# Early-fusion block with eight experts: unrolled expert tiles, weights by DMA into seven slots, two banks each for turned rows and down results

## The chip, the core and the metric

The kernel runs on one core of one Trainium2 chip. The metric is the device time of one execution in microseconds (us), the median of several runs. Lower is better. The engines are TensorE (PE in the profile, its weight loads PEld), VectorE (DVE), ScalarE (ACT), GpSimd (POOL) and SyncE (SP). A "q" behind an engine's name is its sequencer.

## The reference

Patches of four images become 64 tokens each, a class token and 512 text tokens are put beside them (577 rows of 128 numbers per image, 2308 in all), then comes an attention layer with 8 heads, and then a layer of 8 experts. The change touches the experts only:

```python
def _L0_ffn_ref(x, Ws, bs, W1, b1, W2, b2):
    xt = x.reshape(-1, Dd)
    logits = xt @ Ws + bs
    probs = jax.nn.softmax(logits, axis=-1)
    prob_max = jnp.max(probs, axis=-1)
    routes = jnp.argmax(probs, axis=-1)
    onehot = jax.nn.one_hot(routes, W1.shape[0], dtype=xt.dtype)
    def expert_ffn(w1, bb1, w2, bb2):
        h = jax.nn.gelu(xt @ w1 + bb1, approximate=False)
        return h @ w2 + bb2
    y = jax.vmap(expert_ffn)(W1, b1, W2, b2)
    out = jnp.einsum('te,etd->td', onehot, y)
    return (out * prob_max[:, None]).reshape(Bb, Ss, Dd)
...
h = h + _L0_ffn_ref(_layernorm(h, axis=-1), L0_ffn_Ws, L0_ffn_bs, L0_ffn_W1, L0_ffn_b1, L0_ffn_W2, L0_ffn_b2)
```

D = 128, the hidden width is 512, all in float32. Each row goes through the one expert that its router picks.

## The kernel before

Up to about 510 us the kernel computes patches and attention, head by head, with an order written out in the code. Beside it the router places each row in a DRAM table, `by_expert`, sorted by expert in regions of whole tiles. Behind attention DVE works out from the counts which expert each of the SORTED = 25 tiles of 128 rows has (`exi`) and where its rows start (`basei`), and then the expert tiles run. A stored row (ROW = 132 numbers) holds the 128 values, mean, reciprocal deviation, the router's probability (PBEST) and the token's number (TOKEN).

For tile i:

- `load_tiles` (L305 on) on SP, ACT and POOL reads the start from `basei` into a register (L312) and issues the load of 66 KB of rows (L313). SP has 17 of these loads, ACT and POOL 4 each. `loads` ties them to semaphores in groups.
- `normalise_rows` (L974, DVE) normalises the rows into `xf`; `turn_rows` (L1224, PE) transposes them into bank Q; `evacuate_turned` (L526, ACT) copies them to `fT`.
- `expert_weights` (L994, DVE) reads the tile's expert into a register (L971) and copies the expert's first matrix and both biases, WB = 644 columns, from the resident `W1S` (in `stage`) to one of UN = 3 slots `w1` (in `xT_all`).
- `up` (L1231, PE) does four matmuls (eight passes in the trace) into bank i mod 3 of `SL`; `gelu` (L532, ACT) applies the activation to each quarter with its bias, into `hidT`.
- `down` (L1241, PE) reads the expert too (L1220) and does four matmuls with the second matrix from the resident `W2S`, accumulated in bank O.
- `keep_bias` (L990, DVE) copies the second bias away from the slot; `down` on DVE adds it to bank O (L981), copies the token number to `idx` (L982), and scales by PBEST and adds the row (L984), into `yo`.
- POOL writes `yo` with an indirect DMA to the output rows (L688). DVE's sum of tile i waits for the write of tile i - 3 (`out_done`).

Each engine's order comes from `expert_tiles` (L293): tiles 0 to 5 are written out, tiles 6 to 20 stand in a loop of five turns with three tiles each, where addresses come from registers, and tiles 21 to 24 are written out again. In turn i PE does `turn_rows(i+3)`, `up(i+2)`, `down(i)`; ACT `gelu(i+1)`, `evacuate_turned(i+3)`; DVE `normalise_rows(i+4)`, `keep_bias(i+2)`, `expert_weights(i+3)` and `down(i)`. The transpose of tile i + 3 waits until ACT has taken tile i + 2 out of Q, and a down waits for the DVE sum of the tile before (`yb_done`), since Q and O are one bank each. A weights copy waits for the gelu of the tile whose slot it takes.

Of the kernel before, what the change touches and what calls it, by code (L numbers as in the profile page):

```python
# [13 lines left out]
P = 128  # L14


def early_fusion_kernel(
# [34 lines left out]
    LOOPED = (SORTED - AHEAD) // UN  # L52
# [44 lines left out]
    with ExitStack() as ctx:  # L97
# [6 lines left out]
        def sem(name):  # L104
# [86 lines left out]
        idx = sb("idx", [P, UN], U32)  # L191
# [35 lines left out]
        regions = [*slots, Q, O]  # L227
        LG = (NT + 1) * P
# [5 lines left out]
        settled_pool = sem("settled_pool")  # L234
# [43 lines left out]
        sp_rows_in = [sem(f"sp_rows_in{k}") for k in range(len(SP_LOADS))]  # L278
        act_rows_in = [sem(f"act_rows_in{k}") for k in range(len(ACT_LOADS))]
        pool_rows_in = [sem(f"pool_rows_in{k}") for k in range(len(POOL_LOADS))]  # L280
        loads = [*zip(SP_LOADS, sp_rows_in), *zip(ACT_LOADS, act_rows_in), *zip(POOL_LOADS, pool_rows_in)]
        assert sorted(i for group, _ in loads for i in group) == list(range(SORTED))
        b1_turned, b1_ready, gelu_loaded = sem("b1_turned"), sem("b1_ready"), sem("gelu_loaded")
        bias2_ready = sem("bias2_ready")
        w1_ready, xf_ready, f_turned, fT_ready, up_done, gelu_done, down_done, yb_done, yo_ready = (sem(n) for n in (
            "w1_ready", "xf_ready", "f_turned", "fT_ready", "up_done", "gelu_done", "down_done", "yb_done", "yo_ready"))
# [6 lines left out]
        def expert_tiles(eng):  # L293


            for i in range(2 * UN):
                yield i, i % UN, i // UN
            with eng.Fori(2, LOOPED) as u:
                at_u = eng.snap(u * UN)
                for s in range(UN):  # L300
                    yield at_u + s, s, u
            for i in range(LOOPED * UN, SORTED):
                yield i, i % UN, i // UN

        def load_tiles(eng, groups, loaded):  # L305
# [4 lines left out]
            for group, done in zip(groups, loaded):  # L310
                for i in group:
                    base = eng.value_load(basei[0:1, i:i + 1], min_val=0, max_val=BLANK)  # L312
                    eng.dma_start(sorted_in[:, i, :], by_expert[bass.ds(base, P), :]).then_inc(done, 16)  # L313

        def later(i, n):

            return not isinstance(i, int) or i + n < SORTED

        @block.sync
        def _(sp):
# [38 lines left out]
            load_tiles(sp, SP_LOADS, sp_rows_in)  # L361
# [3 lines left out]
        def _(act):  # L365
# [158 lines left out]
            def evacuate_turned(i, s):  # L524
                act.wait_ge(f_turned, i + 1)
                nc.scalar.activation(fT[:, s, :], Q[:, 0:P], ACT.Copy).then_inc(fT_ready, 1)  # L526

            def gelu(i, s):

                act.wait_ge(up_done, i + 1)  # L530
                for c in range(NF):
                    last = nc.scalar.activation(hidT[:, s, c * P:(c + 1) * P], SL[:, s, c * P:(c + 1) * P], ACT.Gelu,  # L532
                                                bias=w1[:, s, FF + c:FF + c + 1])
                last.then_inc(gelu_done, 1)

            load_tiles(act, ACT_LOADS, act_rows_in)
            evacuate_turned(0, 0)
            evacuate_turned(1, 1)
            gelu(0, 0)
            evacuate_turned(2, 2)  # L540
            for i, s, _ in expert_tiles(act):
                if later(i, 1):
                    gelu(i + 1, (s + 1) % UN)
                if later(i, 3):
                    evacuate_turned(i + 3, (s + 3) % UN)
# [3 lines left out]
        def _(pool):  # L549
            n_step = [0]  # L550

            def settle_pool():


                pool.sem_inc(settled_pool)

# [126 lines left out]
            load_tiles(pool, POOL_LOADS, pool_rows_in)  # L683
            for i, s, _ in expert_tiles(pool):

                pool.wait_ge(yo_ready, i + 1)
                settle_pool()
                nc.gpsimd.indirect_dma_start(  # L688
                    out=out_rows, out_offset=bass.IndirectOffsetOnAxis(ap=idx[:, s:s + 1], axis=0),
                    in_=yo[:, s, :], in_offset=None, bounds_check=TOKENS - 1, oob_is_err=False)\  # L690
                    .then_inc(out_done[s], 16)
# [5 lines left out]
        def _(dve):  # L697
# [266 lines left out]
            dve.wait_ge(experts_ready, 1)  # L964
            dve.wait_ge(ld_experts, 16 * 4)

            def row_of(i, c, n):
                return sorted_in[:, bass.ds(i, 1), c:c + n].rearrange("p a c -> p (a c)")

            def expert(i):  # L970
# [319 lines left out]
```

## Time and profile before

| | |
|---|---|
| median of 3 runs | 606.36 us (606.12 to 608.35) |
| profiled execution, its own time | 607.82 us |
| its span | 605.9 us |
| busy: PE, PEld, DVE, ACT, POOL | 546.0, 501.9, 435.1, 363.3, 171.3 us |
| expert tiles, from first row load issue to last output write issue | 528.4 to 599.9 us |
| DMA over the span | 37.18 MB, mean 61 GB/s |

The span is what the profiler recorded on the core; the execution's own time is a little longer. Busy times are shares of the whole span, and the expert tiles are its last eighth. Times in rows are us from the span's start, unless marked ns.

### The profile page before, as it was taken

The numbers are of one execution on the slowest core, as the hardware profiler recorded it, in microseconds if no ns is written. First come the engines' busy times: TensorE is split into PE (matmuls) and PEld (weight loads), VectorE is DVE, ScalarE is ACT, GpSimd is POOL, SyncE is SP. The second block draws the span as 40 slices with busy tenths as digits, with TensorE's granted clock in tenths as the row PEclk, the third lists the DMA queues.
The fourth block names the chain that finished last, engine by engine and source line by source line (L and its number), as shares of the span: only waits on it lengthen the run. The fifth ranks groups of instructions, "written<-read, shape, count | busy, mean of one in ns | idle before, by whom it ended". The sixth has DMA issues, their size and how long they took to land. (4 is left out here: it accounts for less than half of the span.)

```text
span 605.9 us, 13177 instructions
## 1 busy us (share of the span) xinstructions
PE 546.0 (90%) x4058; PEld 501.9 (83%) x4059; DVE 435.1 (72%) x1258; ACT 363.3 (60%) x852; POOL 171.3 (28%) x396
## 2 busy tenths in 40 slices
PE   3897699999999999999999999999999996188983
PEld 3895469999989998998999999999999995077882
DVE  2412677988978988888798897878888885356662
ACT  3103457766767767777676776677767763145551
POOL 3101000023133223223223323313332334524333
PEclk9556899999999999999999999999999998579998
DMA  9809499510110110110011011011101100031000
GB/s 265 186 2 308 104 276 273 136 36 6 37 40 6 36 41 5 35 40 20 22 40 41 2 39 40 3 40 41 27 15 38 41 6 7 16 98 35 20 25 6
DMA packets 38298, 37.18 MB, mean 61 GB/s; under 512 B 2965, under 2 KB 32383, under 8 KB 38108
## 3 DMA queue, kind: packets, MB, share of 16 engines
q1 hardware_dynamic: 33820, 32.07, 21.4%
q0 software_dynamic: 1728, 3.02, 1.7%
q10 hardware_dynamic: 2688, 1.32, 0.9%
q8 instruction: 32, 0.52, 0.3%
q14 instruction: 30, 0.25, 0.1%
HBM read 12.90 MB, written 13.60 MB: 44 GB/s over the span
## 5 line engine op out<-in xcount | busy, mean ns | idle before, releaser
L1159 PE MATMUL O<-V,stage 128*128 128x128 f32 (+1 forms) x1600 | 205.9, 276 | 0.8 <-DVE y_row L830 0.8
L1159 PEld LDWEIGHTS O<-V,stage 128*128 128x128 f32 (+1 forms) x1600 | 191.1, 192 | 2.2 <-issue 1.8
L457 ACT ACTIVATE stage<-PT 128x640 f32<-128x640 f32 x160 | 112.1, 700 | 22.6 <-PE PT L1145 21.8
L449 ACT ACTIVATE prob<-stage,rmax 128x577 f32<-128x577 f32 x160 | 123.6, 772 | 3.3 <-DVE rmax L812 2.3
L805 DVE TENSOR_SCALAR stage<-SL 128x577 f32<-128x577 f32 x160 | 119.7, 748 | 4.7 <-PE SL L1134 4.4
L812 DVE CUSTOM_DVE_ANT_0 stage<-SL,stage 128x577 f32<-128x577 f32 x160 | 120.6, 753 | 1.1
L1134 PE MATMUL SL<-KHL,QS 128*128 128x290 f32 x320 | 117.1, 380 | 4.4 <-issue 4.3
L1145 PE MATMUL PT<-ident,prob 128*128 128x128 f32 (+1 forms) x800 | 115.3, 275 | 0.9
L830 DVE SCALAR_TENSOR_TENSOR y_row<-O,rden,y_row 128x128 f32<-128x128 f32 x160 | 56.1, 351 | 63.5 <-PE O L1159 57.7
L1145 PEld LDWEIGHTS PT<-ident,prob 128*128 128x128 f32 (+1 forms) x800 | 93.0, 142 | 3.3 <-issue 3.3
L1134 PE MATMUL SL<-KHL,QX 128*128 128x290 f32 x320 | 90.9, 298 | 0.0
L1134 PEld LDWEIGHTS SL<-KHL,QS 128*128 128x128 f32 x320 | 61.0, 191 | 15.9 <-issue 9.7
L609 POOL TENSOR_TENSOR spread<-stat,eps 128x1 f32<-128x1 f32 x40 | 7.6, 190 | 221.1 <-DVE stat L846 221.1
L1134 PEld LDWEIGHTS SL<-KHL,QX 128*128 128x128 f32 x320 | 61.2, 191 | 8.2 <-issue 7.4
L441 ACT ACTIVATE V<-Q 128x512 f32<-128x512 f32 x33 | 19.7, 598 | 48.9 <-PE Q L1113 48.9
L532 ACT ACTIVATE V<-SL,xT_all 128x128 f32<-128x128 f32 x100 | 28.5, 368 | 22.3 <-PE SL L1231 22.3
L427 ACT ACTIVATE QS<-Q 64x512 fp32r<-64x512 f32 x40 | 23.7, 593 | 22.3 <-PE Q L1104 21.8
L688 POOL DMA_INDIRECT out_dram<-y_row,idx x25 | 24.9, 995 | 42.0 <-DVE y_row L984 41.2
L1231 PE MATMUL SL<-y_row,xT_all 128*128 128x128 f32 x200 | 30.6, 300 | 5.7 <-DVE xT_all L994 3.9
L1113 PE MATMUL Q<-VO,xT_all 128*128 128x512 f32 x66 | 34.7, 607 | 0.0
L1231 PEld LDWEIGHTS SL<-y_row,xT_all 128*128 128x128 f32 x200 | 26.3, 205 | 9.6 <-DVE xT_all L994 8.4
L419 ACT ACTIVATE KHL<-Q 64x290 fp32r<-64x290 f32 (+1 forms) x48 | 19.5, 407 | 21.0 <-PE Q L1099 20.4
(162 smaller groups left out, 701.1 us busy)
## 6 DMA issues: line engine op xcount, KB each, us to landing
QX<-QS SPq DMA_DIRECT2D x40, 256.0 KB, 3.7
rows_by_expert<-blank SPq DMA_DIRECT2D x8, 1254.0 KB, 13.6
stage<-in_x_dram SPq DMA_DIRECT2D x12, 196.0 KB
stage<-in_L_ffn_W_dram SPq DMA_DIRECT2D x1, 2048.0 KB, 8.6
stage<-in_L_tok_W_dram SPq DMA_DIRECT2D x1, 1176.0 KB, 5.3
V<-rows_by_expert SPq DMA_DIRECT2D x17, 66.0 KB, 1.9
h_row<-in_txt_dram ACTq DMA_DIRECT2D x4, 256.0 KB, 12.7
V<-in_L_attn_Wv_dram SPq DMA_DIRECT2D x1, 512.0 KB, 6.7
```

The source lines that it names most:

```text
L449: nc.scalar.activation(prob[:, g % 2, :], score[:, g % 2, :], ACT.Exp, bias=rmax[:, g % 2:g % 2 + 1], scale=-1.0, accum_out=den[:, g % 4:g ...
L457: nc.scalar.activation(pT[:, g % 2, :], PTf[:, 0:NT * P], ACT.Copy).then_inc(pt_evac, 1)
L532: last = nc.scalar.activation(hidT[:, s, c * P:(c + 1) * P], SL[:, s, c * P:(c + 1) * P], ACT.Gelu, bias=w1[:, s, FF + c:FF + c + 1])
L688: nc.gpsimd.indirect_dma_start(out=out_rows, out_offset=bass.IndirectOffsetOnAxis(ap=idx[:, s:s + 1], axis=0), in_=yo[:, s, :], in_offset= ...
L805: nc.vector.tensor_scalar(zero_mark[:, :], slots[g % 2][:, AT:AT + S], 0.0, -1e9 * K ** 0.5, ALU.is_equal, ALU.mult).then_inc(z_done, 1)
L812: nc.vector.tensor_tensor_reduce(score[:, g % 2, :], slots[g % 2][:, AT:AT + S], zero_mark[:, :], -(K ** -0.5), 3e38, ALU.add, ALU.min, rm ...
L830: nc.vector.scalar_tensor_tensor(out=y_row[:, r, :], in0=O[:, 0:D], scalar=rden[:, g % 4:g % 4 + 1], in1=y_row[:, r, :], op0=ALU.mult, op1 ...
L1113: last = nc.tensor.matmul(to[:, :], xT_all[:, b, t * P:(t + 1) * P], VO[:, c * 512:(c + 1) * 512], start=True, stop=True)
L1134: last = nc.tensor.matmul(slots[g % 2][:, AT + a:AT + z], query[:, r % 2, h, :], KHL[b % 2][:, h, a:z], start=(part == 0), stop=(part == 1))
L1145: last = nc.tensor.transpose(PTf[0:n, t * P:(t + 1) * P], prob[:, g % 2, t * P:t * P + n], ident[:, :])
L1159: last = nc.tensor.matmul(O[:, 0:D], pT[0:n, g % 2, t * P:(t + 1) * P], Vt[b % 2][0:n, t, h * D:(h + 1) * D], start=(t == 0), stop=(t == NX))
L1231: last = nc.tensor.matmul(SL[:, s, c * P:(c + 1) * P], w1[:, s, c * P:(c + 1) * P], fT[:, s, :], start=True, stop=True)
```

## The change

The loop over tiles goes: all 25 tiles are written out on every engine, so `idx`, `expert_tiles`, `later` and `settle_pool` go too, and rows and token numbers are read in place (POOL's write takes the token number from `sorted_in`). The DVE copy of the weights goes. SP issues a DMA from `W1S` to one of HELD = 7 slots, in `V1`, the attention's second value buffer. The slot keeps its biases until the tile's DVE sum, so `keep_bias` goes, and weights i wait for the sum of tile i - 7. Turned rows alternate between Q and a bank of PT, down results between O and the other bank of PT; a down waits for the sum two tiles back. ACT loads the rows of tiles 1 and 5, POOL of 2, 3, 4, 6, 7 and 8, SP of 0 and, between its weight loads, 9 to 24. Every row load has its own semaphore.

```diff
-    LOOPED = (SORTED - AHEAD) // UN
+    HELD = 7
...
-        xf, fT, yo, bias2 = (y_flat[:, n * UN * D:(n + 1) * UN * D].rearrange("p (s d) -> p s d", s=UN)
-                             for n in range(4))
-        w1 = xT_all[:, :, :].rearrange("p b n -> p (b n)")[:, 0:UN * WB].rearrange("p (s f) -> p s f", s=UN)
+        xf, fT, yo = (y_flat[:, n * UN * D:(n + 1) * UN * D].rearrange("p (s d) -> p s d", s=UN)
+                      for n in range(3))
+        w1 = V1[:, 0:HELD * WB].rearrange("p (s f) -> p s f", s=HELD)
...
+        turned = Q[:, 0:P], PT[:, 1, 0:P]
+        downs = O[:, 0:D], PT[:, 0, 0:D]
...
-        SP_LOADS = [[0], [1], [2, 3], [4, 6], [8, 10, 12, 14, 16, 18, *range(20, SORTED)]]
-        ACT_LOADS = [[5], [7, 11, 19]]
-        POOL_LOADS = [[9, 13, 15, 17]]
+        ACT_LOADS = [1, 5]
+        POOL_LOADS = [2, 3, 4, 6, 7, 8]
...
+        def load_rows(eng, i):
+
+            base = eng.value_load(basei[0:1, i:i + 1], min_val=0, max_val=BLANK)
+            eng.dma_start(sorted_in[:, i, :], by_expert[bass.ds(base, P), :]).then_inc(rows_in[i], 16)
...
-            load_tiles(sp, SP_LOADS, sp_rows_in)
+
+            def load_weights(i):
+                if i >= HELD:
+                    sp.wait_ge(yb_done, i - HELD + 1)
+                e = sp.value_load(exi[0:1, i:i + 1], min_val=0, max_val=E - 1)
+                sp.dma_start(w1[:, i % HELD, :], W1S[:, bass.ds(e * WB, WB)]).then_inc(w1_in[i % HELD], 16)
+
+            await_rows(sp)
+            load_rows(sp, 0)
+            sp.wait_ge(experts_ready, 1)
+            sp.wait_ge(b1_ready, 1)
+            sp.wait_ge(pv_done, LAST)
+            for i in range(HELD):
+                load_weights(i)
+            for i in range(HELD, SORTED):
+                if i + 2 < SORTED:
+                    load_rows(sp, i + 2)
+                load_weights(i)
...
+            for i in range(SORTED):
                 pool.wait_ge(yo_ready, i + 1)
-                settle_pool()
                 nc.gpsimd.indirect_dma_start(
...
+            def normalise_rows(i):
+                dve.wait_ge(rows_in[i], 16)
+                if i >= UN:
+                    dve.wait_ge(f_turned, i - UN + 1)
+                nc.vector.tensor_scalar(xf[:, i % UN, :], sorted_in[:, i, 0:D], sorted_in[:, i, MEAN:MEAN + 1],
+                                        sorted_in[:, i, RSTD:RSTD + 1], ALU.subtract, ALU.mult).then_inc(xf_ready, 1)
+
+            def down(i):
                 dve.wait_ge(down_done, i + 1)
...
+                if i >= UN:
+                    dve.wait_ge(out_done[i % UN], 16 * (i // UN))
+                nc.vector.tensor_tensor(yo[:, i % UN, :], downs[i % 2], w1[:, i % HELD, FF + NF:WB], ALU.add)\
+                    .then_inc(yb_done, 1)
+                dve.wait_ge(yb_done, i + 1)
...
-            def expert_weights(i, s):
-
-                nc.vector.tensor_copy(w1[:, s, :], W1S[:, bass.ds(expert(i) * WB, WB)]).then_inc(w1_ready, 1)
...
+            for i in range(SORTED):
+                if i + AHEAD < SORTED:
+                    normalise_rows(i + AHEAD)
+                down(i)
...
+            def turn_rows(i):
                 pe.wait_ge(xf_ready, i + 1)
...
+                if i >= 2:
+                    pe.wait_ge(fT_ready, i - 1)
+                nc.tensor.transpose(turned[i % 2], xf[:, i % UN, :], ident[:, :]).then_inc(f_turned, 1)
+
+            def up(i):
+
+                pe.wait_ge(w1_in[i % HELD], 16 * (i // HELD + 1))
                 pe.wait_ge(fT_ready, i + 1)
...
+            def down(i):
+                e = pe.value_load(exi[0:1, i:i + 1], min_val=0, max_val=E - 1)
                 pe.wait_ge(gelu_done, i + 1)
...
+                if i >= 2:
+                    pe.wait_ge(yb_done, i - 1)
```

DVE before, one tile inside the loop. ISA and REGISTER_ALU rows are register steps, L971 reads the expert, L994 is the weights copy from `stage` to `w1` in `xT_all`:

```order
L974 ISA [waits f_turned]
L974 ISA
L974 TENSOR_SCALAR y_row<-V 128x128
L990 COPY y_row<-xT_all 128x128 [waits w1_ready]
L971 ISA [waits bias2_ready,gelu_done]
L971 TENSOR_LOAD exi
L971 ISA x2
L994 ISA
L994 COPY xT_all<-stage 128x644
L981 TENSOR_TENSOR y_row<-O,y_row 128x128 [waits out_done1,down_done]
L982 ISA
L982 COPY idx<-V 128x1
```

DVE after the change, two tiles in the middle (L959 normalises, L966 adds the bias, L969 scales):

```order
L959 TENSOR_SCALAR y_row<-V 128x128 [waits f_turned,rows_in13]
L966 TENSOR_TENSOR y_row<-PT,V 128x128 [waits out_done0,down_done]
L969 SCALAR_TENSOR_TENSOR y_row<-y_row,V 128x128 [waits yb_done]
L959 TENSOR_SCALAR y_row<-V 128x128 [waits f_turned,rows_in14]
L966 TENSOR_TENSOR y_row<-O,V 128x128 [waits out_done1,down_done]
L969 SCALAR_TENSOR_TENSOR y_row<-y_row,V 128x128 [waits yb_done]
```

Of a tile's five operations and its register steps three operations are left, and the sum now reads O and PT in turn.

SP before, at the end of its stream, two of its 17 row loads (L312 reads the start, L313 loads):

```order
L312 TENSOR_LOAD basei
L312 ISA x2
L313 ISA
L313 DMA V<-rows_by_expert 128x132
L312 TENSOR_LOAD basei
L312 ISA x2
L313 ISA
L313 DMA V<-rows_by_expert 128x132
```

SP after the change, from weights 6 to weights 7 and on (L296 and L297 load rows, L343 reads the expert, L344 loads weights from `stage` to `V1`):

```order
L343 TENSOR_LOAD exi
L343 ISA x2
L344 ISA
L344 DMA V1<-stage 128x644
L296 TENSOR_LOAD basei
L296 ISA x2
L297 ISA
L297 DMA V<-rows_by_expert 128x132
L343 TENSOR_LOAD exi [waits yb_done]
L343 ISA x2
L344 ISA
L344 DMA V1<-stage 128x644
```

SP's last DMAs were row loads without a wait between them; now each pair of a row load and a weight load has a wait for DVE's sum in its middle, 16 times, and two weight loads follow alone.

## Rows read from the trace of the kernel before

**Rows 1.** Stretches: start:end, length, busy us (instructions) per engine, PEclk, DMA share, GB/s
```profile
530.00:538.00 8.00, 5.24 (x21) 4.24 (x21) 3.62 (x11) 2.18 (x9) 1.63 (x3) 0.50 0.48 119
549.00:591.00 42.00, 37.72 (x285) 33.73 (x286) 27.60 (x102) 22.94 (x82) 15.70 (x16) 1.00 0.07 22
```

**Rows 2.** Timeline of PE: start, us, operation, [idle before, releaser]
```profile
532.38 2.05 PE L1231 MATMUL SL<-y_row,xT_all 128*128 128x128 f32 x8 [1.02 <-ACT y_row L526]
...
539.26 1.06 PE L1241 MATMUL O<-stage,V 128*128 x8
540.16 0.27 PE L1224 MATMUL Q<-ident,y_row 128*128 128x128 f32 x1
...
542.05 0.27 PE L1224 MATMUL Q<-ident,y_row 128*128 128x128 f32 x1
...
549.92 1.16 PE L1231 MATMUL SL<-y_row,xT_all 128*128 128x128 f32 x8 [0.56 <-DVE xT_all L994]
...
591.60 1.16 PE L1231 MATMUL SL<-y_row,xT_all 128*128 128x128 f32 x8
```

**Rows 3.** Who waited for whom, 549 to 591 us: total us, times, longest
```profile
DVE xT_all L994 <- issue: 8.5, 17, 0.7
...
PE SL L1231 <- DVE xT_all L994: 3.9, 8, 0.6
```

**Rows 4.** Timeline of DVE, one tile in the loop
```profile
554.05 0.50 DVE L994 COPY xT_all<-stage 128x644 f32 x1 [0.66 <-issue]
554.46 0.28 DVE L981 TENSOR_TENSOR y_row<-O,y_row 128x128 f32<-128x128 f32 x1
...
555.00 0.35 DVE L984 SCALAR_TENSOR_TENSOR y_row<-y_row,V 128x128 f32<-128x128 f32 x1 [0.19 <-DVE idx L982]
555.31 0.35 DVE L974 TENSOR_SCALAR y_row<-V 128x128 f32 x1
...
556.27 0.50 DVE L994 COPY xT_all<-stage 128x644 f32 x1 [0.48 <-issue]
```

**Rows 5.** Timeline of an early output write and of the last tile
```profile
543.91 1.00 POOL L688 DMA_INDIRECT out_dram<-y_row,idx  x1 [0.81 <-issue]
...
596.11 1.15 PE L1241 MATMUL O<-stage,V 128*128 x8 [0.65 <-DVE idx L982]
...
597.69 0.35 DVE L984 SCALAR_TENSOR_TENSOR y_row<-y_row,V 128x128 f32<-128x128 f32 x1
598.91 0.97 POOL L688 DMA_INDIRECT out_dram<-y_row,idx  x1 [0.84 <-DVE y_row L984]
```

**Rows 6.** Chain that ended last, SP's last two row loads: start, us, what
```profile
544.28 0.27 SPq L312
545.00 0.34 SPq L313
545.38 0.34 SPq L312
```

**Rows 7.** The tile QX (queries exchanged, SBUF to SBUF): issue ns min/median/max; landing
```profile
L351 SPq DMA_DIRECT2D QX<-QS x20: 461/462/769, 68.4 to 475.9; - x20
...
L352 SPq DMA_DIRECT2D QX<-QS x20: 472/597/599, 69.0 to 476.4; - x20
...
DMA to landing us min/median/max: 3.1/3.7/5.5
```

**Rows 8.** Stretches: two query parts; row loads alone; output writes alone
```profile
457.00:459.50 2.50, 2.50 (x24) 2.48 (x22) 2.23 (x6) 2.11 (x6) 0.00 (x0) 1.00 0.85 210
534.00:536.00 2.00, 1.54 (x8) 1.17 (x7) 0.97 (x5) 1.31 (x5) 0.00 (x0) 0.50 0.27 71
556.00:558.00 2.00, 2.00 (x18) 1.87 (x17) 1.44 (x6) 1.22 (x5) 0.97 (x1) 1.00 0.10 33
```

**Rows 9.** DMA issues of the page: KB each, median us to landing
```profile
out_dram<-y_row,idx POOLq DMA_INDIRECT x25, 2.2
...
V<-rows_by_expert POOLq DMA_DIRECT2D x4, 66.0 KB, 2.7
```

**Rows 10.** Line 357, the writes of blank rows: issue ns min/median/max
```profile
L357 SPq DMA_DIRECT2D rows_by_expert<-blank x8: 617/4468/5246, 69.6 to 99.8; - x8
```

More of the change, by code:

```diff
@@ L272, in early_fusion_kernel @@
         rows_out = [sem(f"rows_out{t}") for t in range(NT)]
[L275 to L282 removed]
+        ACT_LOADS = [1, 5]
+        POOL_LOADS = [2, 3, 4, 6, 7, 8]
+        rows_in = [sem(f"rows_in{i}") for i in range(SORTED)]
+        w1_in = [sem(f"w1_in{s}") for s in range(HELD)]
         b1_turned, b1_ready, gelu_loaded = sem("b1_turned"), sem("b1_ready"), sem("gelu_loaded")
[L284 to L286 removed]
+        xf_ready, f_turned, fT_ready, up_done, gelu_done, down_done, yb_done, yo_ready = (sem(n) for n in (
+            "xf_ready", "f_turned", "fT_ready", "up_done", "gelu_done", "down_done", "yb_done", "yo_ready"))
         out_done = [sem(f"out_done{s}") for s in range(UN)]
@@ L290, in early_fusion_kernel, with await_rows @@
         block = ctx.enter_context(nc.Block())
[L293 to L305, printed above, removed]
+        def await_rows(eng):
             eng.wait_ge(bases_ready, 1)
@@ L309, in load_tiles @@
                 eng.wait_ge(rows_out[t], 16 * (1 + len(range(t, TILES, NT))))
[L310 to L317, printed above, removed]
+        def load_rows(eng, i):
+            base = eng.value_load(basei[0:1, i:i + 1], min_val=0, max_val=BLANK)
+            eng.dma_start(sorted_in[:, i, :], by_expert[bass.ds(base, P), :]).then_inc(rows_in[i], 16)
         @block.sync
@@ L987, in keep_bias @@
-            def keep_bias(i, s):
-                dve.wait_ge(w1_ready, i + 1)
-                nc.vector.tensor_copy(bias2[:, s, :], w1[:, s, FF + NF:WB]).then_inc(bias2_ready, 1)
-            def expert_weights(i, s):
-                nc.vector.tensor_copy(w1[:, s, :], W1S[:, bass.ds(expert(i) * WB, WB)]).then_inc(w1_ready, 1)
-            dve.wait_ge(b1_ready, 1)
-            def wait_loads(first, end):
-                for group, loaded in loads:
-                    if first <= group[0] < end:
-                        dve.wait_ge(loaded, 16 * len(group))
@@ L1026, in _ @@
+            for i in range(AHEAD):
+                normalise_rows(i)
+            for i in range(SORTED):
+                if i + AHEAD < SORTED:
+                    normalise_rows(i + AHEAD)
+                down(i)
         @block.tensor
@@ L1244, in down @@
                 last.then_inc(down_done, 1)
-            turn_rows(0, 0)
-            up(0, 0)
-            turn_rows(1, 1)
-            up(1, 1)
-            turn_rows(2, 2)
-            for i, s, _ in expert_tiles(pe):
-                if later(i, 3):
-                    pe.wait_ge(fT_ready, i + 3)
-                    turn_rows(i + 3, (s + 3) % UN)
-                if later(i, 2):
-                    up(i + 2, (s + 2) % UN)
-                down(i, s)
+            turn_rows(0)
+            up(0)
+            turn_rows(1)
+            up(1)
+            turn_rows(2)
+            for i in range(SORTED):
+                if i + 3 < SORTED:
+                    turn_rows(i + 3)
+                if i + 2 < SORTED:
+                    up(i + 2)
+                down(i)
 _INS = ['x', 'txt', 'L0_tok_W', 'L0_tok_b', 'L0_tok_class_token', 'L0_tok_pos_embed', 'L0_attn_Wq', 'L0_attn_Wk',
```

103 lines of the change are left out of this document (28 added, 75 removed).

## The prediction

> **What bounds the kernel now.** I read the table of stretches first. The change touches only the expert tiles, from 528 us to the end; all ahead of it is the same program. In the cold stretch TensorE has a granted clock of 0.50 (1.2 GHz), in the long one 1.00 (2.4 GHz) and is 37.7 of 42 us busy [rows 1]. That looks like a TensorE bound, but the timeline says otherwise. Where nothing holds it back, one transpose stands 1.89 us behind the one before (540.16 to 542.05). Later, the matmuls into the hidden bank run from 549.92 (tile 7) to 591.60 (tile 24): 17 tiles in 41.68 us, 2.45 us each [rows 2]. So some 0.56 us a tile is lost. The waits name the loser: TensorE waits for DVE's copy of the weights, and ahead of that copy DVE stands 17 times, 8.5 us in total, with "issue", that is, waiting for nothing but its own register work [rows 3]. The DVE timeline shows it: copy, sum, scaling and normalising follow each other without a wait for another engine, and the next copy is 2.22 us behind the last [rows 4]. DVE's stream of instructions, with its value loads and address arithmetic, sets the pace; TensorE is next, 0.56 us below.
>
> **The change, part by part.**
>
> *DVE.* Per tile go the weights copy (0.50), the value load and register steps ahead of it (the 0.48 of idle), the bias copy, the index copy and the loop's address steps. What stays is the normalising (0.35), the sum (0.28) and the scaling (0.35) [rows 4], 0.98 us and a short semaphore wait that the index copy covered: about 1.2 us, hidden under any pace that follows. The second bank for turned rows and for down results takes away the wait of a down for the sum before it, 0.65 us each for the last two tiles [rows 5]; in the middle it only gives slack.
>
> *TensorE.* The work per tile is the same, so its floor is 1.89 us.
>
> *POOL.* Output writes stay, one a tile, 0.97 to 1.00 us each, and one that nobody held back came 0.81 us behind the end of the one before [rows 5]. Its floor is 1.78 us, just below TensorE's. The dropped semaphore step I cost at nothing, since that floor is hidden; if TensorE's cover were gone, POOL would bound at 1.8.
>
> *SP.* Here the new work lies. Today SP issues 17 row loads and is done by 546.5. One costs a value load, register steps and the issue: 1.10 us from one value load to the next (544.28 to 545.38), 0.72 of it ahead of the issue and 0.34 in it [rows 6]. After the change SP issues one row load, seven weight loads, and then in turn a row load and a weight load for tiles 7 to 22, then two weight loads. Each weight load waits for the sum of the tile seven back; behind that wait stand the next row load and the next weights. Its issue is not in the trace. Row loads give 0.34 from below; the exchange of queries, 256 KB in each of two parts, gives 0.46 and 0.60 [rows 6, 7]. Weights are 322 KB, so I take 0.46, the lone one of these, since the 0.60 stands right behind another. A pair then costs 1.10 + 1.22 = 2.32 us, more than TensorE's 1.89. From below it is 2.20, from above 2.46.
>
> *The DMA engines.* The two query parts, 512 KB, filled 0.85 of 2.5 us: 2.12 us, 247 GB/s. Weights of 329,728 bytes then take 1.33 us of all 16 engines. A row load takes 0.30 (0.27 of a window at one per 1.1 us), an output write 0.20 [rows 8]. That makes 1.83 us a tile, below 1.89: carried, barely. A query part lands 3.1 us after its issue at the least, 3.7 in the median of both [rows 7]; the first of each pair has the way to itself, so with 66 KB more I take 3.4 for weights, and 4.4 as an upper end for company in the queue.
>
> The Trainium skill's page "DMA: Bandwidth & Descriptors", section "Anatomy of one DMA — SWDGE (gpsimd) path", fits a DMA as about 2.0 us plus its bytes at 436 GB/s, which is 2.8 us for weights and would take 0.6 us off the delay below; the 3.1 of the smaller query part speaks against it.
>
> **The sum.** *Start.* SP issues row 0 at 528.4 as now, and the first weights 1.1 us later at 529.6. Landing at 3.4 puts the first up at 533.0 against 532.38 [rows 2]: +0.6, and all of the cold part shifts with it, the down of tile 0 from 539.26 to 539.9 and the up of tile 3 from 540.3 to 540.9. The six other first loads are issued every 1.2 us and drain at 1.33 plus the row loads beside them; the fourth stands at about 538, ahead of its use. Bounds: 0, if weights land like a row load of POOL's queue, 2.7 [rows 9], and +1.6 with a landing of 4.4.
>
> *By TensorE alone.* The last up starts at 540.9 + 21 x 1.89 = 580.6 in place of 591.60: -11.0. Behind it, the write of the last tile is 7.3 us away today (598.91). The three last downs draw together (0.9 apart), but three writes must then pass POOL 1.78 apart: 1.0 to the down of tile 22, 2.8 from a down to its write [rows 5], 3.6 for two more writes: 7.4. Nothing is gained there. The tail from the last write to the end, 7.0 us, is not touched. Result: -10.9.
>
> *By SP.* The sum of tile 0 is done some 1.4 us behind its down's start, 541.3. Weights 7 are issued 0.72 later and land at 545.4. Fifteen pairs on, weights 22 land at 545.4 + 15 x 2.32 = 580.2; TensorE would want them at 540.9 + 19 x 1.89 = 576.8. So the slack of 3 us is used up at tile 14, TensorE then goes at SP's 2.32, and the end comes 3.4 us later. Tiles 23 and 24 have no row load before them, and TensorE follows at 1.89. Sum: -11.0 + 3.4 = **-7.6 us**.
>
> Against the profiled execution's 607.82 us (span 605.9) that is 600.2. The median of the runs shown, 606.36, lies 1.5 below that execution, so I put the forecast at **598.8 us**. A measurement of this kernel tells 0.5%, 3 us, from no change.
>
> **The rivals.**
>
> *TensorE is the bound* (SP's pair is nearer 2.0, or its lag never catches the slack): -11.0, 595.4. For it: four tiles of slack at the start, and a pair of 2.2 costs only 1.6. Against it: the measured 1.10 of a lone row load.
>
> *Output writes come home late.* DVE's sum of tile i waits until the write of tile i-3 has landed. A round is 2.2 from issue to landing [rows 9], 0.75 for sum and scaling, 0.9 from DVE's end to POOL's start (597.69 + 0.35 to 598.91) [rows 5], 3.9 in all, for three tiles: room up to 5.7. If a write waits behind two weight loads in its engines' queues, 2 x 1.33 more, the round is 6.6, 2.2 a tile from tile 3 on: 20 x 0.3 = 6.2 of the 11.0 lost, -4.8, 601.6. Against: only one weight load is issued per 2.3 us, so two seldom stand ahead.
> The Trainium skill's "DMA: Bandwidth & Descriptors", section "Queues, rings and completion order", says that an engine changes queue only after a whole packet of some 9 to 17 descriptors; by that a write would wait for a weight load's whole share, which speaks for this rival.
>
> *The gain is eaten by the weights' way.* From an up to the up five tiles on lie 2.4 (down and sum), 0.8 (SP) and the landing L: 5 paces = 3.2 + L. Today's 2.45 comes back at L = 9.0, and the time is about 606. Query parts landed at 5.5 at worst [rows 7], beside the blank writes.
>
> *Slower: the queues fill and SP's issue blocks.* The writes of blank rows did that: 4.47 us in the median for an issue [rows 10]. With 25 weights in the engines from 529.6, the last up can't be ahead of 529.6 + 25 x (w + 0.5), w being the engines' time for weights. With w = 1.33 that is 575, no bound. It passes today's end by 3 us once w is 2.1 us, 157 GB/s; at w = 2.4 the last up comes at 602, +10.5, 616.9. Against: the pair of query parts moved at 247 GB/s on the same way, SBUF to SBUF.
>
> **How the numbers follow.** SP as the bound 0.48, TensorE 0.24, late output writes 0.12, gain eaten 0.10, slower 0.06. The predicted time is that of the first, 598.8. Its own range is -9.4 (pair of 2.20) to -4.5 (2.46 and a landing 1.0 longer), 597.0 to 601.9. The range takes in TensorE's case with no late start (-11.6, 594.8) and the late writes: 594.8 to 603.0; outside lie the two last cases, 0.16. Faster by over 0.5% is the sum of the first three, 0.84; within 0.5% 0.10; slower 0.06.
>
> **What would show it.** Right: DVE under 1.3 us busy a tile; the DMA share about 0.8 from 542 on; weight issues of about 0.46 and pairs at 2.3; tiles at 1.89 until about 14, then 2.3 with the ups waiting for a DMA into V1. Wrong: ups that never wait for weights (TensorE's case); DVE's sum waiting for an output write (late writes); weights landing after 5 us or more; issues of several us on SP. A first up later than 534.6 would break the start term.

## The result and the profile after

The changed kernel takes 599.88 us in the median (598.92 to 600.41), the kernel before in the same runs 607.18. The ratio is 0.9875, with a 95% interval of 0.9853 to 0.9896: 7.3 us faster. The forecast was 598.8 with a range of 594.8 to 603.0. It stood on a median of 606.36 for the kernel before, which came out 0.8 higher here. The profiled execution of the changed kernel took 600.37 us, its span is 598.8, 7.1 under that of before.

Stretches of the changed kernel, with the columns of [rows 1]:

```profile
530.00:538.00 8.00, 6.51 (x27) 5.77 (x28) 0.69 (x2) 3.01 (x12) 1.89 (x4) 0.50 0.85 299
540.00:556.00 16.00, 16.00 (x145) 16.00 (x145) 7.98 (x27) 10.74 (x41) 7.85 (x8) 1.00 0.53 177
556.00:584.00 28.00, 24.25 (x203) 22.80 (x202) 10.52 (x36) 16.09 (x60) 11.64 (x12) 1.00 0.55 187
```

From 540 to 556 us TensorE is busy all the time; from 556 to 584 it is idle for 3.8 of 28 us. DVE has fallen from 0.66 of the time [rows 1] to 0.5 and less, and the DMA engines, at 0.07 before, work more than half of it. The timeline of PE, to be set beside [rows 2]:

```profile
530.78 2.07 PE L1185 MATMUL SL<-y_row,V 128*128 128x128 f32 x8 [0.87 <-DMA V<-stage]
...
538.09 1.90 PE L1195 MATMUL O<-stage,V 128*128 x8
...
539.94 1.06 PE L1185 MATMUL SL<-y_row,V 128*128 128x128 f32 x8
...
557.00 1.06 PE L1185 MATMUL SL<-y_row,V 128*128 128x128 f32 x8
...
559.73 1.16 PE L1185 MATMUL SL<-y_row,V 128*128 128x128 f32 x8 [0.67 <-DMA V<-stage]
...
570.07 1.16 PE L1185 MATMUL SL<-y_row,V 128*128 128x128 f32 x8 [1.73 <-DMA V<-stage]
...
575.33 1.16 PE L1185 MATMUL SL<-y_row,V 128*128 128x128 f32 x8 [0.80 <-DMA V<-stage]
...
585.28 1.06 PE L1185 MATMUL SL<-y_row,V 128*128 128x128 f32 x8
```

L1185 is `up`, the first product of a tile. That of tile 3 starts at 539.94, that of tile 12 at 557.00: nine tiles at 1.90 us, the pace of TensorE when nothing holds it back (its floor). Then the ups wait for a DMA into the slots, at tile 13 first, at 17 most, at 19 again. From tile 3 to tile 24 it is 45.34 us, against 51.33 before (540.27 to 591.60) and 39.8 at the floor. So 5.5 us are lost to weights that come late. SP's queue shows why (start and length of each issue):

```profile
541.02 0.51 SPq L344 DMA_DIRECT2D V<-stage  x1
542.28 0.35 SPq L297 DMA_DIRECT2D V<-rows_by_expert  x1
543.48 0.51 SPq L344 DMA_DIRECT2D V<-stage  x1
...
576.04 0.50 SPq L344 DMA_DIRECT2D V<-stage  x1
577.30 0.35 SPq L297 DMA_DIRECT2D V<-rows_by_expert  x1
578.63 2.96 SPq L344 DMA_DIRECT2D V<-stage  x3
```

The weights of tile 7 are issued at 541.02, those of tile 22 at 578.63: 15 pairs in 37.6 us, 2.51 each, while TensorE needs a tile's weights every 1.9. What a pair consists of, from the lines that read the expert, load the weights and read a row start (ns min/median/max; landing is the time from an issue to the semaphore that tells the data is there, here for the weights):

```profile
L343 SPq TENSOR_LOAD <-exi x25: 266/380/566, 527.4 to 580.4; - x25
...
L344 SPq DMA_DIRECT2D V<-stage x25: 493/500/552, 528.1 to 581.1; - x25
...
DMA to landing us min/median/max: 2.5/2.7/4.5
...
L296 SPq TENSOR_LOAD <-basei x17: 263/267/482, 525.9 to 576.6; - x17
```

A value load took 0.27 before [rows 6]. Here the load of the expert takes 0.38 in the median, that of the row start still 0.27; the issue takes 0.50 where a row load's takes 0.35; and a landing varies from 2.5 to 4.5 us.

### The profile page after: what moved, and what is told of

Its sections match the earlier page's. It is cut to its first block and busy times, and to the rows that moved or that the text cites. A ratio compares the mean times of both kernels' runs of the same rounds, so it can differ in the third digit from the quotient of the medians.

```text
span 598.8 us, 12876 instructions
## 1 busy us (share of the span) xinstructions
PE 541.2 (90%) x4058; PEld 500.7 (84%) x4058; DVE 417.3 (70%) x1182; ACT 362.2 (60%) x852; POOL 171.7 (29%) x398
## 5 line engine op out<-in xcount | busy, mean ns | idle before, releaser
L527 ACT ACTIVATE V<-SL,V 128x128 f32<-128x128 f32 x100 | 28.5, 368 | 18.4 <-PE SL L1185 18.4
L1185 PE MATMUL SL<-y_row,V 128*128 128x128 f32 x200 | 29.8, 297 | 4.8 <-DMA V<-stage 4.1
L679 POOL DMA_INDIRECT out_dram<-y_row,V x25 | 24.3, 974 | 33.9 <-DVE y_row L969 32.9
L1185 PEld LDWEIGHTS SL<-y_row,V 128*128 128x128 f32 x200 | 26.7, 208 | 6.7 <-DMA V<-stage 5.1
```

What stands on the lines that cost most here:

```text
L527: last = nc.scalar.activation(hidT[:, i % UN, c * P:(c + 1) * P], SL[:, i % UN, c * P:(c + 1) * P], ACT.Gelu, bias=w1[:, i % HELD, FF + c: ...
L679: nc.gpsimd.indirect_dma_start(out=out_rows, in_=yo[:, i % UN, :], in_offset=None, bounds_check=TOKENS - 1, oob_is_err=False, out_offset=b ...
L1185: last = nc.tensor.matmul(SL[:, i % UN, c * P:(c + 1) * P], w1[:, i % HELD, c * P:(c + 1) * P], fT[:, i % UN, :], start=True, stop=True)
```

## The experiments

Each chip has its own level, so every kernel was timed against the kernel before on the same chip; the ratio is what compares across groups. "3 to 24" is the time from the up of tile 3 to that of tile 24 in the trace, and "cold" that from the first up to the up of tile 3.

| kernel | median us | before us | ratio (95%) | 3 to 24 | cold |
|---|---|---|---|---|---|
| before | 607.18 | 607.18 | 1 | 51.3 | 7.9 |
| changed | 599.88 | 607.18 | 0.9875 (0.9853 to 0.9896) | 45.3 | 9.2 |
| e1 row loads off SP | 595.85 | 608.35 | 0.9800 (0.9772 to 0.9828) | 40.0 | 9.1 |
| e2 unrolled, DVE copy | 594.82 | 608.35 | 0.9790 (0.9759 to 0.9821) | 40.5 | 7.2 |
| e3 one bank each | 600.65 | 608.35 | 0.9879 (0.9849 to 0.9909) | 45.0 | 7.3 |
| e4 changed again | 600.00 | 608.35 | 0.9858 (0.9828 to 0.9888) | 45.4 | 8.1 |
| e5 unroll only | 600.19 | 609.44 | 0.9860 (0.9822 to 0.9898) | 40.7 | 9.3 |
| e6 half weights | 600.84 | 609.44 | 0.9856 (0.9827 to 0.9886) | 44.1 | 9.2 |
| e7 four slots | 622.03 | 609.44 | 1.0231 (1.0159 to 1.0303) | 64.6 | 7.4 |
| e8 extra load on SP | 611.35 | 609.44 | 1.0033 (1.0014 to 1.0051) | 54.7 | 7.6 |
| e9 e2 and warm | 595.04 | 608.05 | 0.9784 (0.9760 to 0.9808) | 40.5 | 8.1 |
| e10 code shifted | 601.61 | 608.05 | 0.9910 (0.9880 to 0.9939) | 45.5 | 9.0 |
| e11 changed and warm | 600.05 | 608.05 | 0.9870 (0.9845 to 0.9894) | 45.0 | 8.0 |
| e12 e2 again | 594.59 | 608.05 | 0.9784 (0.9762 to 0.9805) | 40.5 | 7.0 |

### Who makes the weights late: SP or the DMA engines

**e1_rows_off_sp.**

```diff
-        POOL_LOADS = [2, 3, 4, 6, 7, 8]
+        POOL_LOADS = [2, 3, 4, 6, 7, 8, 9, 10, 11, 12, 13, 14]
...
+            for i in (15, 16, 17):
+                load_rows(sp, i)
             for i in range(HELD, SORTED):
-                if i + 2 < SORTED:
-                    load_rows(sp, i + 2)
                 load_weights(i)
+                if i % 2 == 1 and 18 + (i - HELD) // 2 < SORTED:
+                    load_rows(sp, 18 + (i - HELD) // 2)
```

> The changed kernel with the row loads taken off SP where it is late: POOL loads rows 9 to 14 as well, SP loads 15 to 17 in its idle time behind weights 6, and the last seven stand behind every second weight load. The bytes moved are the same. Theory A, SP's pair of loads (2.5 us in the changed kernel's trace) sets the pace from tile 13 on: the ups no longer wait for weights, the 21 tiles from the up of tile 3 to that of tile 24 take 21 x 1.89 = 39.7 us in place of 45.3, and the time falls by 4.5 to 5.6 us, to about 594.5. Theory B, the weights come late because the DMA engines are loaded (landings of up to 4.5 us): the same bytes in less time make landings no shorter, the waits stay, and the time stays above 598.5.

595.85 us, 4.15 under the changed kernel on the same chip. The stretch from 549 to 579 us of its trace:

```profile
549.00:579.00 30.00, 29.95 (x269) 29.77 (x268) 14.80 (x49) 20.96 (x80) 15.27 (x16) 1.00 0.58 207
```

TensorE is idle for 0.05 of 30 us, and the DMA engines move more than in the changed kernel (207 GB/s). No up waits for weights there. So the engines carry the traffic, and SP's order of issues was the bound: theory A.

**e8_sp_extra_load.**

```diff
                 if i + 2 < SORTED:
                     load_rows(sp, i + 2)
+                sp.value_load(basei[0:1, i:i + 1], min_val=0, max_val=BLANK)
                 load_weights(i)
```

> The changed kernel with one more value load on SP (with its register steps, nothing done with it) in each of the 18 turns from tile 7 on. Theory A, SP bounds: a turn costs about 0.6 to 0.75 more, 3.1 to 3.25 with both loads, and weights 22 are issued 15 turns on, 9 to 11 us later: 609 to 612, with waits from tile 10 or so on. Theory B, landings bound and SP has room: 600 to 602.

611.35 us, ratio 1.0033, which is 10.6 us over the changed kernel at its ratio of 0.9858 on this chip. Two turns of SP's queue:

```profile
558.03 0.51 SPq L344 DMA_DIRECT2D V<-stage  x1
559.30 1.07 SPq L297 DMA_DIRECT2D V<-rows_by_expert  x1
561.65 0.51 SPq L344 DMA_DIRECT2D V<-stage  x1
562.91 0.35 SPq L297 DMA_DIRECT2D V<-rows_by_expert  x1
564.63 0.50 SPq L344 DMA_DIRECT2D V<-stage  x1
```

The typical turn is 3.0 us (561.65 to 564.63), one in this piece 3.6 as a row load's issue took 1.07; over 15 turns it is 3.11 (542.37 to 589.09) in place of 2.51. The stretch "3 to 24" grew by 9.3. SP's extra work shows in full in the kernel's time: theory A again, and a kernel with that load is slower by 0.3% than the one before the change. A small part of it goes over TensorE's clock: behind a wait of 2.30 us for the weights of tile 12 it was granted 0.50 from 564 to 566 us, and the ups of tiles 12 and 13 took 1.41 and 1.57 us in place of 1.06.

The value loads of this run show something more:

```profile
L356 SPq TENSOR_LOAD <-basei x18: 265/410/555, 540.2 to 591.7; - x18
...
L343 SPq TENSOR_LOAD <-exi x25: 263/269/660, 530.2 to 592.2; - x25
```

L356 is the added load, which stands where the expert's stood, right behind a row load's issue, and it is slow now, though it reads `basei`; the expert's load behind it is back at 0.27. So it is the place in the turn that makes a value load slow, not what it reads.

**e6_half_weights.** From tile 7 on only 322 of the 644 columns move, so the output is not the reference's.

```diff
-                sp.dma_start(w1[:, i % HELD, :], W1S[:, bass.ds(e * WB, WB)]).then_inc(w1_in[i % HELD], 16)
+                n = WB if i < HELD else WB // 2
+                sp.dma_start(w1[:, i % HELD, 0:n], W1S[:, bass.ds(e * WB, n)]).then_inc(w1_in[i % HELD], 16)
```

> The changed kernel, where the weight loads from tile 7 on move only the first 322 of the 644 columns, so that those tiles compute in part with the weights and biases that stood in the slot. SP issues as many DMAs as before. Theory A, SP's pair of loads is the bound: it stays near 2.4 us, the waits shrink only by what a landing gets shorter, and the time is 598.5 to 600. Theory B, the traffic is the bound, by late landings and by slower value loads on SP beside it (0.38 us in the median for the expert's, 0.27 before the change): pairs fall to 2.2, the waits go, and the time is 595 to 597.

600.84 us, the ratio of the changed kernel. SP's expert loads and the DMA's landing:

```profile
L345 SPq DMA_DIRECT2D V<-stage x25: 493/500/1196, 531.8 to 584.2; - x25
...
DMA to landing us min/median/max: 2.0/2.2/3.9
```

Half the bytes land 0.5 us sooner and issue no faster. The value load of the expert fell to 0.27 us in the median, as theory B has it, but the pairs still took 2.45 us on average (one issue of 1.20 among them) and "3 to 24" fell by 1.3 only. The traffic's part is small; the price of a DMA here is paid per DMA on the queue that issues it.

**e7_four_slots.**

```diff
-    HELD = 7
+    HELD = 4
...
-                if i + 2 < SORTED:
+                if 9 <= i + 2 < SORTED:
```

> The changed kernel with four slots for weights in place of seven. The round from an up over the down two tiles back, its sum, SP and the landing to the up two tiles on is 2.4 + 0.8 + 2.7 = 5.9 us and must fit in two tiles. Theory A, this round then bounds: 2.95 a tile, 21 tiles in 62 us in place of 45.3, about 616. Theory B, SP's pair of 2.5 bounds here too, only from the first tiles on, since the slack is gone: about 605.

622.03 us. Ups in the middle:

```profile
586.01 1.16 PE L1185 MATMUL SL<-y_row,V 128*128 128x128 f32 x8 [0.72 <-DMA V<-stage]
...
588.95 1.16 PE L1185 MATMUL SL<-y_row,V 128*128 128x128 f32 x8 [0.78 <-DMA V<-stage]
...
591.85 1.16 PE L1185 MATMUL SL<-y_row,V 128*128 128x128 f32 x8 [0.74 <-DMA V<-stage]
```

From tile 8 on it is 2.9 us a tile, and every up waits. The round of down, sum, SP and landing, 5.9 us by estimate, does set the pace once it has two tiles only. The total came 6 us above the 616 expected. Of that, 2.6 lie in "3 to 24": the weights of tile 6 landed 4.9 us behind their issue (548.13 to 553.07), TensorE waited 3.7 us for them, and its granted clock was 0.50 from 553 to 556, so that their up took 2.07 us. Some 2 us are the level of this chip (609.44 for the kernel before, where the result had 607.18). Seven slots leave five tiles for the same round, and that is why it isn't the bound in the changed kernel.

### Which part of the change brings the gain

**e2_unrolled_dve_copy.** SP loads rows only; DVE copies, with the same seven slots and two banks.

```diff
+            def expert_weights(i):
+                e = dve.value_load(exi[0:1, i:i + 1], min_val=0, max_val=E - 1)
+                nc.vector.tensor_copy(w1[:, i % HELD, :], W1S[:, bass.ds(e * WB, WB)]).then_inc(w1_ready, 1)
...
                 if i + AHEAD < SORTED:
                     normalise_rows(i + AHEAD)
+                if i + UN < SORTED:
+                    expert_weights(i + UN)
                 down(i)
...
-                pe.wait_ge(w1_in[i % HELD], 16 * (i // HELD + 1))
+                pe.wait_ge(w1_ready, i + 1)
```

> The changed kernel with the weights copied by DVE again (into the seven slots, read in place, tiles written out, two banks kept); SP loads only rows. Theory A, before the change it was DVE's register work in the loop that cost, not the copy: written out, DVE needs 1.0 us for its three operations, 0.5 for the copy and some 0.4 for the value load that is not hidden, about 1.9 to 2.0 a tile, and the kernel comes to about 596, ahead of the changed kernel's 599.9, since no DMA is waited for. Theory B, the copy itself is too much for DVE (1.0 + 0.5 + 0.72 of value load and register steps + semaphore waits, 2.4 a tile): 604 to 606.

594.82 us, 5.2 under the changed kernel, and 594.59 when run again as e12. Its timeline of DVE, to be set beside [rows 4]:

```profile
551.73 0.50 DVE L962 COPY V<-stage 128x644 f32 x1 [0.21 <-issue]
552.47 0.29 DVE L953 TENSOR_TENSOR y_row<-PT,V 128x128 f32<-128x128 f32 x1 [0.25 <-PE PT L1194]
552.80 0.35 DVE L956 SCALAR_TENSOR_TENSOR y_row<-y_row,V 128x128 f32<-128x128 f32 x1
553.07 0.34 DVE L946 TENSOR_SCALAR y_row<-V 128x128 f32<-128x128 f32 x1
553.62 0.50 DVE L962 COPY V<-stage 128x644 f32 x1 [0.21 <-issue]
```

The same copy, 0.50 us, now has 0.21 of idle ahead of it in place of 0.48 to 0.66, and DVE even waits 0.25 for TensorE. One copy stands 1.89 us behind the other: TensorE's floor.

**e5_unroll_only.** The kernel before, its loop written out and nothing else (`row_of` then takes a plain index too).

```diff
-            for i in range(2 * UN):
-                yield i, i % UN, i // UN
-            with eng.Fori(2, LOOPED) as u:
-                at_u = eng.snap(u * UN)
-                for s in range(UN):
-                    yield at_u + s, s, u
-            for i in range(LOOPED * UN, SORTED):
+            for i in range(SORTED):
                 yield i, i % UN, i // UN
```

> The kernel before, with nothing but its loop written out: all 25 tiles stand in each engine's program, the weights copy, the bias copy, the index copy, three slots and one bank each stay. Theory A, the loop's register steps on DVE are the whole of what the change gained: tiles take 1.98 to 2.0 us each, as the written-out tiles 3 to 6 of the kernel before did, 21 of them 41.8 in place of 51.3, and the time is 597 to 599, no worse than the changed kernel's 600. Theory B, the bias and index copies and the shared slots cost too (DVE at 2.2 a tile): 602 to 604.

600.19 us at a ratio of 0.9860, the changed kernel's own. Its "3 to 24" is 40.7 us, 1.94 a tile. Two turns of DVE in the middle:

```profile
561.49 0.49 DVE L988 COPY xT_all<-stage 128x644 f32 x1
562.20 0.29 DVE L975 TENSOR_TENSOR y_row<-O,y_row 128x128 f32<-128x128 f32 x1 [0.22 <-PE O L1235]
...
563.39 0.50 DVE L988 COPY xT_all<-stage 128x644 f32 x1
```

The copies stand 1.90 us apart, none has idle ahead of it, and DVE's sum waits for TensorE: all six DVE operations of a tile (there are six before the change, not five: L974, L990, L994, L981, L982 and L984) fit beside TensorE's work once the steps for looped addresses are gone. The value load of the expert is still there. The loop went on all engines at once, so that it was DVE's part of it which held the tiles back rests on the waits: before, TensorE waited for DVE's copy and DVE for nothing but its register work [rows 3]; here DVE waits for TensorE.

This kernel is 0.007 of ratio above e2, and its profiled span is 4.7 us longer. In the traces 1.6 us of that lie ahead of the first up, 2.1 in the cold part, 0.3 in "3 to 24" and 0.96 at the end (7.3 us from the last up to the last write, 6.35 in e2). How much of the first two belongs to the program isn't shown: both differ by as much between traces of kernels that are the same there.

**e3_one_bank_each.**

```diff
-        turned = Q[:, 0:P], PT[:, 1, 0:P]
-        downs = O[:, 0:D], PT[:, 0, 0:D]
+        turned = Q[:, 0:P], Q[:, 0:P]
+        downs = O[:, 0:D], O[:, 0:D]
...
-                if i >= 2:
-                    pe.wait_ge(fT_ready, i - 1)
+                if i >= 1:
+                    pe.wait_ge(fT_ready, i)
...
-                if i >= 2:
-                    pe.wait_ge(yb_done, i - 1)
+                if i >= 1:
+                    pe.wait_ge(yb_done, i)
```

> The changed kernel with one bank for turned rows (Q) and one for down results (O), as before. Theory A, the second banks give only slack, since a transpose is taken out of its bank 0.5 us after its start and a sum is done 1.4 us after a down's start, under a tile's 1.89: within 0.5 us of the changed kernel in the middle, and up to 1 us more at the last three downs, 600 to 601. Theory B, the banks carry part of the gain (each tile waits some 0.2 us): 603 to 605.

600.65 us against 600.00. In the trace TensorE's downs waited 1.2 us in all for DVE's sum, at the last two tiles and at none in the middle. There the second banks are slack. At the end they are worth 0.6 us: from the last up to the last write it is 6.94 us here and 6.33 in the changed kernel and its repeat. The timing can't tell that from nothing.

**e4_changed_again.**

> The changed kernel once more, on the chip of these three, to compare them with. 599 to 601 expected, and SP pairs of 2.5 us again. If the late start of the fast clock (539.8 us in its trace against 538.3 before) is a matter of this program and not of one execution, it is seen again; if the 1.5 us by which its expert tiles began earlier come from the attention part by chance, it may be gone.

600.00 us. The pairs are 2.51 us again. The cold part is 8.1 us in place of 9.2, and the first row load is issued at 527.93, where the profiled run of the result had 526.88 and the kernel before 528.40. Over all traces of the changed kernel and its variants, which are the same program up to this point but for e9 to e11, it lies between 526.88 and 530.63 (e6). So the early start doesn't belong to the program, and of the cold part 1 us is chance.

### Two side questions

**e10_code_shifted.** Four times in these traces a packet of 16 KB of code moves through one of the 16 DMA engines while the expert tiles run.

```diff
+            for _ in range(24):
+                nc.tensor.matmul(SL[:, 3, 0:8], ident[:, :], W2S[:, 0:8], start=True, stop=True)
             pe.wait_ge(experts_ready, 1)
```

> The changed kernel with 24 matmuls of 8 columns into an unused bank ahead of the expert tiles: 96 more instructions in TensorE's stream (two weight loads and two matmuls each), a little over two tiles of its code. In the changed kernel's trace and its repeat the late weights are those of tiles 13, 17 and 19 (landings of 3.8 to 4.2 us where the median is 2.7), and in each of these stretches a packet of code moves (16 KB on one queue at 13 and 19, 8 KB on another at 17). Theory A, a code packet on one of the 16 DMA engines holds that engine's share of the weights: the 16 KB packets move to about tiles 11 and 17, and the late landings go with them, while the one at 17 stays. Theory B, the lateness comes from how output writes, row loads and weights meet: it stays at 13, 17 and 19. The time stays within 2 us of the changed kernel's.

601.61 us, 1.6 over e11 on the same chip. Queues of the changed kernel from 556 to 560 us, where the weights of tile 13 are late (packets, MB, share of 16 engines):

```profile
q1 hardware_dynamic: 336, 0.48, 34.1%
...
q8 instruction: 1, 0.02, 1.5%
q14 instruction: 1, 0.01, 0.5%
```

1.5% of 16 engines for 4 us is 0.96 us on one engine, close to what that landing took beyond the median (3.8 us, from the issue at 555.90 to the up at 559.73, for 2.7). In e10 the 16 KB packet has left this stretch:

```profile
q1 hardware_dynamic: 493, 0.58, 44.8%
...
q14 instruction: 1, 0.01, 0.5%
```

and its late weights are these:

```profile
564.66 1.16 PE L1187 MATMUL SL<-y_row,V 128*128 128x128 f32 x8 [0.53 <-DMA V<-stage]
...
567.00 1.16 PE L1187 MATMUL SL<-y_row,V 128*128 128x128 f32 x8 [0.18 <-DMA V<-stage]
...
570.52 1.16 PE L1187 MATMUL SL<-y_row,V 128*128 128x128 f32 x8 [1.36 <-DMA V<-stage]
```

Tile 13 waits no more (0.3 us beyond its pace), the longest wait is at tile 17, where a 16 KB packet (564 to 568) and an 8 KB one (568 to 572) move, and tile 21, with a packet from 576 to 580, waits too while 19 does not. Positions follow the code, as theory A says. But e11, with only 16 instructions more, has its largest wait at 17 and a smaller one at 15, which its shift alone doesn't explain. That a code packet lengthens a landing is supported by the positions, not settled by them. It could only decide where the lag shows; that there is a lag is SP's doing, since in e1 the same packets cost no wait after tile 8.

**e9_copy_and_warm and e11_changed_and_warm.**

```diff
+            for _ in range(4):
+                nc.tensor.matmul(SL[:, 3, 0:512], ident[:, :], W2S[:, 0:512], start=True, stop=True)
             pe.wait_ge(experts_ready, 1)
```

> The kernel of e2 (tiles written out, weights copied by DVE) with four matmuls of 512 columns into an unused bank, behind the router's last work and ahead of the first expert tile, where TensorE stood idle for 8.8 us. In the runs so far the clock stood at 0.50 from about 512 us to somewhere between 535 and 544, 4 to 9 us behind the first up, and the ups of tiles 0 to 3 took 2.1 to 3.7 us each. Theory A, TensorE's idle stretch is what lets the clock drop so long, and work in it brings it back: the clock reaches 1.00 by the first up or soon behind it, ups 0 to 3 take some 6 us in place of 7.2 to 9.2, and the time falls by 1 to 3 us under e2's. Theory B, the first tiles wait for rows and transposes anyhow, and the clock comes no sooner: no change, or up to 1 us more.

> The changed kernel with the same four matmuls of 512 columns ahead of the expert tiles as e9. SP's loads from tile 7 on start from the sum of tile 0, so an earlier fast clock moves them too. Theory A, 1 to 3 us under the changed kernel's 600. Theory B, no change.

> The kernel of e2 once more, on the chip of these, to set e9 against. Ratio to the kernel before 0.978 to 0.980 again.

595.04 against 594.59 for e12, and 600.05 at a ratio of 0.9870: no change, theory B. The timeline of PE in e9 shows what went wrong with the idea:

```profile
521.88 5.58 PE L1169 MATMUL SL<-stage,ident 128*128 128x512 f32 x8
530.69 0.30 PE L1179 MATMUL Q<-ident,y_row 128*128 128x128 f32 x1 [3.23 <-DVE y_row L946]
531.45 1.13 PE L1186 MATMUL SL<-y_row,V 128*128 128x128 f32 x8 [0.46 <-DVE V L962]
...
533.15 2.05 PE L1186 MATMUL SL<-y_row,V 128*128 128x128 f32 x8 [0.46 <-ACT y_row L508]
```

The clock did rise early. The added matmuls end at 527.5, the first up runs at 2.4 GHz (1.13 us), and the second at 1.2 GHz again (2.05), after 3.2 us of idle ahead of the first transpose. Only the first tile gained.

## Why the prediction was right, and where it missed

**What bounds the kernel before.** Right in the mechanism, and e5 shows it: with the loop written out and every DVE operation kept, a tile costs 1.94 us in place of 2.45. It was DVE's register work, and of that the steps for looped addresses, since the value load of the expert stays in e5; it was not the copy. I had not drawn the conclusion that this gain needs no DMA of the weights at all: e2 does without it and is the fastest kernel here, and the DMA cost some 5 us against it.

**DVE and TensorE after.** Right. 25 times 0.35, 0.34 and 0.29 us are left, and TensorE's pace is 1.90 while nothing is late.

**The bound after: SP.** Right: nine tiles at the floor, then ups that wait for a DMA, from tile 13 (14 was forecast), and e1 and e8 move it both ways. The size was off. The term "a pair costs 2.32" measured 2.51. The row load's half is right, 0.75 from the end of the issue before it and 0.35 in it, 1.10 as forecast. The weights' half, put at 1.22, is some 1.4: the issue takes 0.50, not 0.46, and the value load of the expert 0.38 in the median, not 0.27. I had priced it like a row start's, from a time when the DMA engines had little to do beside it. Fifteen pairs make 37.6 us in place of 34.8. The landing went the other way: 3.4 was taken from the query exchange, 2.7 was measured. Here the fit of the Trainium skill's page "DMA: Bandwidth & Descriptors", section "Anatomy of one DMA — SWDGE (gpsimd) path", which gives 2.8 us for weights, agrees with the trace, although it is a fit for DMAs that GpSimd issues and these are SP's, and my objection from the query rows was wrong, for the median at least. In all, late weights cost 5.5 us where 3.4 was forecast.

**The DMA engines.** Too dear by far: 1.83 us a tile and a share of about 0.8 were forecast, the share is 0.55 of a pair's 2.51 us, 1.4 us of engine time, for one load of weights, one of rows and rather more than one write. The 1.33 us for weights came from the query parts at 247 GB/s; the first stretch above moved 299 GB/s at a share of 0.85. It did no harm here, as these engines weren't the bound, and in e1 they carried the same loads at TensorE's full pace with a share of 0.58; but "carried, barely" was wrong.

**The start.** The first up comes 3.9 us behind SP's first issue (526.88 to 530.78), as before (4.0); the +0.6 didn't come, since weights landed sooner. But the first three tiles took 9.2 us, not 7.9, because the fast clock came later: the granted clock left 0.50 between 539 and 540 us, where before it was between 538 and 539, though the first up was 1.6 us earlier. Over all these traces the cold part lies between 7.0 and 9.3 us, and differs by 1.0 between two executions of the changed kernel.

**The end.** I forecast no gain behind the last up, with a floor of 1.78 us for POOL's writes. That floor was wrong:

```profile
542.64 0.35 DVE L984 SCALAR_TENSOR_TENSOR y_row<-y_row,V 128x128 f32<-128x128 f32 x1
```

```profile
589.05 0.97 POOL L679 DMA_INDIRECT out_dram<-y_row,V  x1 [1.14 <-DVE y_row L969]
590.33 0.97 POOL L679 DMA_INDIRECT out_dram<-y_row,V  x1 [0.30 <-DVE y_row L969]
591.61 0.97 POOL L679 DMA_INDIRECT out_dram<-y_row,V  x1 [0.30 <-issue]
```

The first line is of the kernel before, the others of the changed one. Writes that nobody holds back go 1.28 us apart here. The write at 543.91 in [rows 5], with its gap of 0.81, was held back by DVE: its scaling ended at 542.99, and 0.9 us from there to POOL's start is what the last tile of [rows 5] shows too. The stretch from the last up to the last write is 6.33 us in place of 7.31; by e3, 0.6 of this 1.0 is the second banks' doing, which the forecast had let vanish behind POOL.

**The sum by stages**, spans 605.9 to 598.8: an earlier first row load, -1.5; the cold part and the way to it, +1.2; tile 3 to 24, -6.0; the end, -1.0; behind the last write, +0.2. That makes -7.1. Forecast were 0, +0.6, -8.2, 0 and 0. So the total, 599.88 for 598.8, is closer than its parts, and that is luck: the tiles gained 2.2 us less, and 1.7 of it came back from an early start by chance and from the end.

**The rivals.** TensorE as the bound is excluded by the waits, and is what e1 made. Late output writes: DVE's sum waited for a write twice, 2.3 us in all, and no up was late for it in "3 to 12"; the landing of writes rose from 2.2 to 2.6 us. The rule in the section "Queues, rings and completion order" of the Trainium skill's page "DMA: Bandwidth & Descriptors" did not show as a bound at this load. Weights' way: e7 is that case, with four slots. The slower case, a blocked issue, did not come: the longest issue of weights took 0.55 us (single ones took 0.9 in e1 and 1.2 in e6).

## What to carry to other kernels

Before a copy is moved from a busy engine to a DMA, take away what stands around the copy: in this loop with addresses in registers, DVE's register steps cost half a microsecond a turn, and the copy itself, once they were gone, nothing. A DMA with a dynamic address costs its queue a value load, register steps and the issue, here 1.1 us for rows and 1.2 to 1.4 for weights, and hardly less at half the bytes; count these per turn on the issuing engine as one counts matmuls on TensorE, and spread them over queues with idle time. A price read in a quiet stretch or behind a hidden wait (a value load, a gap between writes) holds for that place: look for the same operation in the place that it will have, or back to back. And before a change is kept as a whole, its parts are tried apart: here one part brought all of the gain, and the other took some of it away.

## What the runs showed of the hardware that was not expected

- Behind an idle stretch TensorE's clock came back to 2.4 GHz at different times: within the second up in e12 (533.44, 1.64 us long, behind a first up at 530.72), within the down at 538.09 in the changed kernel. The cold part took 9.2 and 8.1 us in two executions of the changed kernel, 7.2 and 7.0 in two of e2's. In e9 it stood at 1.00 from 526 to 531 us, with TensorE idle most of that time, and was back at 0.50 by 533. It also fell in the middle of the tiles: to 0.50 from 553 to 556 us in e7, behind 3.7 us without work, and from 564 to 566 in e8, behind 2.3; in the changed kernel, behind 1.7 us at tile 17, the up took 1.16 us, the fast clock's time.
- A value load on SP, 0.27 us in the median before, took 0.38 in one place of the turn, behind a row load's issue, and 0.27 there with half the bytes; in the other place, behind the weights' issue, it stayed at 0.27 (0.28 at most from 541 us on). In e8 a load added in the first place took 0.41, and the one moved behind it 0.27.
- The issue of a DMA of 128 rows took 0.50 us for 2576 and for 1288 bytes a row between places in SBUF, and 0.35 for 528 bytes a row out of DRAM.
